# Decoder layer with experts: pads of one block per expert, written between the row blocks, and the late plan in three pieces

**Profiler page.** How to read it: one execution, slowest core, us unless ns; L and a number is a source line. 1 busy time by engine, 2 the same in 40 slices (tenths; PEclk the granted TensorE clock), 3 DMA queues, 4 the chain that set the end, 5 groups by cost and what they waited for, 6 DMA issues and landing times.

```text
span 722.5 us, 14811 instructions
## 1 busy us (share of the span) xinstructions
PE 612.6 (85%) x5571; PEld 442.3 (61%) x5571; DVE 468.4 (65%) x877; ACT 290.0 (40%) x535; POOL 298.0 (41%) x339
## 2 busy tenths in 40 slices
PE   1389999999999999999999999999973579999700
PEld 0256576776767767667676776766652368888500
DVE  2555577777877778777787777885552274555345
ACT  3341643535536455454553635434310123334214
POOL 1223132433365553655535553332111366766524
PEclk9666999999999999999999999999965599999955
DMA  8300300122033524425244141064299645555295
GB/s 277 106 24 19 117 24 16 35 86 87 24 145 105 202 73 153 155 95 203 70 156 156 35 144 29 12 231 170 103 430 400 248 133 158 174 155 177 104 338 207
DMA packets 40807, 100.64 MB, mean 139 GB/s; under 512 B 16377, under 2 KB 16762, under 8 KB 37378
## 3 DMA queue, kind: packets, MB, share of 16 engines
q1 hardware_dynamic: 33954, 67.76, 27.8%
q0 software_dynamic: 5632, 15.16, 6.1%
q10 hardware_dynamic: 1152, 16.78, 5.7%
HBM read 64.48 MB, written 43.58 MB: 150 GB/s over the span
## 4 chain that ended last, share of the span: by engine, by line
PE 72%; POOL 9%; DVE 5%; DMA 4%; issue 3%; ACT 2%; SPq 1%; ACTq 0%; POOLq 0%
PE banks L238 15%; PE banks L240 14%; PE banks L239 14%; POOL w_landing L738 5%; PE banks L1086 4%; PE banks L1122 4%; PE banks L1096 3%; DMA xs<-xg_rows 2%; POOL xg_rows L755 2%; PE banks L1106 2%; PE banks L1353 2%; PE banks L1192 2%; PE banks L1116 2%; PE banks L1112 2%; PE banks L1199 2%
## 5 line engine op out<-in xcount | busy, mean ns | idle before, releaser
L826 DVE TENSOR_REDUCE row_max<-banks 100x16 fp32r<-100x1600 f32 x32 | 58.3, 1821 | 18.3 <-PE banks L1106 18.3
L238 PE MATMUL banks<-w_qkv_hi,xT_hi 128*100 128x512 f32 (+1 forms) x128 | 46.1, 360 | 15.9 <-ACT route_r L500 15.9
L238 PE MATMUL banks<-ew,xsT_hi 128*128 x128 | 54.3, 424 | 3.8 <-issue 3.7
L882 DVE RECIPROCAL recip<-banks 128x400 f32<-128x400 f32 x16 | 42.5, 2658 | 17.4 <-PE banks L1192 17.4
L731 POOL TENSOR_TENSOR k_parts<-qk,k_parts 100x128 fp32r<-100x128 f32 x32 | 17.5, 567 | 87.7 <-ACT k_parts L500 87.7
L240 PE MATMUL banks<-ew,xsT_lo 128*128 x128 | 51.6, 403 | 0.0
L239 PE MATMUL banks<-ew,xsT_hi 128*128 x128 | 51.4, 401 | 0.0
L644 ACT ACTIVATE probs<-banks 100x800 f32<-100x800 f32 x64 | 50.0, 836 | 2.1 <-PE banks L1116 1.1
L670 ACT ACTIVATE ys<-ys,gate 128x512 f32<-128x512 f32 x32 | 23.2, 724 | 66.4 <-DVE ys L1064 58.2
L722 POOL TENSOR_TENSOR rot_c<-qk,cos_t 100x640 f32<-100x640 f32 x16 | 25.5, 1592 | 56.2 <-DVE qk L907 37.7
L786 POOL DMA_INDIRECT yt_rows<-ys,target x32 | 31.3, 978 | 39.5 <-ACT ys L670 38.6
(11 more groups left out here) (229 smaller groups left out, 1695.3 us busy)
## 6 DMA issues: line engine op xcount, KB each, us to landing
ew_rows<-w_landing SPq DMA_DIRECT2D x16, 1024.0 KB, 5.4
ew<-ew_rows ACTq DMA_DIRECT2D x8, 2048.0 KB, 21.5
xs<-xg_rows SPq DMA_DIRECT2D x32, 264.0 KB, 2.8
w_landing<-in_w_exp SPq DMA_DIRECT2D x8, 1024.0 KB, 5.3
xg_rows<-in_blank SPq DMA_DIRECT2D x8, 792.0 KB, 15.7
xT_in<-in_xT SPq DMA_DIRECT2D x16, 200.0 KB, 4.2
xin<-in_x SPq DMA_DIRECT2D x16, 200.0 KB
first<-yt_rows SPq DMA_DIRECT2D x12, 256.0 KB, 5.7
```

The lines of the kernel that those rows point to most:

```text
L238: nc.tensor.matmul(out, a_hi, b_hi, start=first, stop=False)
L826: return v.reduce_max(dst, scores4.rearrange("q s (j k) -> q s j k", j=J), AX_X)
L882: v.reciprocal(xrecip[:], G[0][:, 0:XC * T]).then_inc(xrecip_done, 1)
```

**Starting point.**

| what | before |
|---|---|
| median of 3 runs | 728.75 us (724.55 to 729.51) |
| the profiled execution, its own time | 724.26 us |
| its span in the profile | 722.5 us |
| TensorE busy | 612.6 us (85%) |
| VectorE busy | 468.4 us (65%) |
| ScalarE busy | 290.0 us (40%) |
| GpSimd busy | 298.0 us (41%) |
| bytes moved by DMA | 100.64 MB, mean 139 GB/s |

**Task.**

```python
x = _layernorm(x + attn(x))              # 32 query heads, 8 key heads, rotary positions
x = _layernorm(x + xattn(x, ctx_512))    # causal, 16 heads
logits = einsum('td,ed->te', x, gate_w)  # 8 experts
top_w, top_i = top_k(logits, 2)
gates[t, top_i] = softmax(top_w)
y = einsum('td,edo->eto', x, expert_w) + expert_b
x = _layernorm(x + einsum('te,eto->to', gates, y))
```

**Modification.** A pad now has one block for each expert. It begins behind the rows of all 16 batches, so its address is known only when all counts are: the product that gives the addresses (`FILLED`) moves from the attention part to `count_all`, and the copy of it (`fill_at`) to the head of the late plan. SyncE writes two pads after each of the row loads 6, 7, 8 and 9, and the scatters of the last two batches wait for no pad. `plan_late` is cut into `plan_sizes`, `plan_ends` and `plan_late`, run by VectorE after blocks 3, 4 and 5.

```diff
-PADS = 3 * BLK
+PADS = BLK
+PAD_AT = 6
...
-                sp.wait_ge(fill_ready, 2)
-                for e in range(E):
+                def pad(e):
                     row = sp.value_load(fill_at[:, e:e + 1], min_val=0, max_val=SPARE - PADS)
                     sp.dma_start(xg_rows[bass.ds(row, PADS), :], blank_c).then_inc(padded, 16)
...
                     load_rows(i)
+                    if i == PAD_AT:
+                        sp.wait_ge(fill_ready, 2)
+                    if PAD_AT <= i < PAD_AT + E // 2:
+                        pad(2 * (i - PAD_AT))
+                        pad(2 * (i - PAD_AT) + 1)
...
-                    if e >= SAFE:
-                        pool.wait_ge(padded, 16 * E)
...
                         dve.wait_ge(fill_done, 1)
-                        v.tensor_copy(fill_at, FILLED[0:1]).then_inc(fill_ready, 1)
                         v.tensor_scalar(settled, SETTLED[0:1], 1.0 - BLK, None, ALU.add).then_inc(fill_ready, 1)
...
-                    dve.wait_ge(fill_ready, 2)
+                    dve.wait_ge(fill_ready, 1)
...
-                def plan_late():
-                    late = slice(EARLY, NBLK)
+                late = slice(EARLY, NBLK)
+
+                def plan_sizes():
                     dve.wait_ge(fill_done, 2)
+                    v.tensor_copy(fill_at, FILLED[0:1]).then_inc(fill_ready, 1)
...
                     v.scalar_tensor_tensor(jump[:, E:], spare_used[:, 0:E], float(-BLK), jump[:, E:], ALU.mult, ALU.add).then_inc(plan_step, 1)
+
+                def plan_ends():
                     dve.wait_ge(plan_step, 17)
...
                     v.tensor_tensor(passed[:], passed[:], jump.unsqueeze(1).to_broadcast([1, LATE, 2 * E]), ALU.mult)\
                         .then_inc(plan_step, 1)
+
+                def plan_late():
                     dve.wait_ge(plan_step, 21)
...
                     if i == 3:
+                        plan_sizes()
+                    if i == 4:
+                        plan_ends()
+                    if i == 5:
                         plan_late()
...
-                            mm(FILLED, everyone[0:KR], counts[0:KR], start=True, stop=True)
                             mm(SETTLED, everyone[0:T], counts[0:T], start=True, stop=True).then_inc(fill_done, 1)
-                            pe.wait_ge(fill_ready, 2)
+                            pe.wait_ge(fill_ready, 1)
...
                 def count_all():
                     pe.wait_ge(counted, B + 1)
+                    mm(FILLED, everyone[0:KR], counts[0:KR], start=True, stop=True)
                     mm(TOTAL, everyone[0:T], counts[0:T], start=True, stop=True).then_inc(fill_done, 1)
```

**Predicted.** The prediction took the DMA engines, not TensorE, to bound the kernel where the change acts. Its terms, -13.5 - 3 + 1 = -15.5 us, led from 728.75 to about 713 us, range 707 to 720.

**Outcome.** The kernel now needs 1.6% less time.

| what | before | after |
|---|---|---|
| median of the runs | 729.13 us (724.55 to 736.11, 4 runs) | 714.66 us (712.56 to 722.36, 4 runs) |
| the profiled execution, its own time | 724.26 us | 712.56 us |
| its span | 722.5 us | 710.8 us |
| last product of the attention part to first product of a row block (the turn) | 550.86 to 570.93: 20.07 us | 552.50 to 559.56: 7.06 us |
| first product of a row block to the start of the last sum (the row blocks) | 570.93 to 681.54: 110.61 us | 559.56 to 670.11: 110.55 us |

The ratio of the times is 0.9839 (95% interval 0.9803 to 0.9875): the kernel is 1.6% faster. Some executions of a kernel take about 1% longer at a lower granted clock (736.11 us here); the ratios of this document leave them out, and one experiment, whose profiled execution is of that kind, is read in its row blocks alone.

A forecast was written before the change was run, and what follows sets the result against it.

The forecast's parts named there:

- The term of the turn: Before the first row blocks: taking 6.5 MB of pads out of this stretch saves 13.5 us, capped at 14.1 us.
- The opposite case: First row blocks: weights hold rows until about 569, returned pads starve blocks some 5 us; end near 734; no separate chance.
- The term of the plan: In the row blocks: the late plan in three pieces mostly fits VectorE's slack, saving 3 us of a 3.75 us stop.
- the price of the pads among the row blocks: After four row loads: 2.2 MB of pads, about 5 us of DMA, hidden by three row buffers, charged 1 us.

**Why the prediction was right, and which term was not.**

**What made the kernel faster.** Eight pads of 792 KB, 6.5 MB, shared the DMA engines with the experts' weights just ahead of the first row loads, and TensorE waited for those rows. With the pads cut to 264 KB and moved behind the first rows, the turn, from the last product of the attention part to the first product of a row block, fell from 20.07 to 7.06 us, by 13.0 us; nothing else of the kernel became shorter. Eight writes of the old size put back there, for which nothing waited, brought the turn back to 20.05 us and the kernel to 726.12 us, 1.0027 of before. So the bytes are the cause, and not the wait of the last scatters for the pads, which also went.

They did it by way of the weights. In the kernel before, the pads had landed by 558.67 us, but the weights, put off by them (1.34 MB of them moved from 540 to 550 us, in the kernel after 4.34), were still coming: from 560 to 565 us they took 1.77 MB and the row loads 0.23 MB, and the second rows, for which TensorE waited, came at 569.72 us. In the kernel after, no weight was moved any more from 555 us on.

**The term of the turn held.** The prediction took the pads' bytes over the measured rate (15.7 us), saw that an undisturbed row load caps the saving at 14.1 us, and took 13.5, on the condition that the weights alone would have drained by then; 13.0 was measured, and they had. With writes of a third of the size put back the turn was 11.49 us. Both steps of the dose, 4.43 us for 2.16 MB and 8.56 us for 4.33 MB, are 2.0 us per MB, a little under the 2.4 us that the mean rate of 414 GB/s gives. By the same dose the smaller size alone would have brought about 8.6 us, the move the other 4.4. The opposite case was that the weights, and not the pads, hold back the rows until about 569 us. The weights did stand beside the rows to the last, but only because the pads had delayed them.

The Trainium skill's page "DMA: Bandwidth & Descriptors", section "Where 436 GB/s comes from", works out 435.2 GB/s for the 16 ports through which a core's DMA engines reach SBUF. It says too that transfers between HBM and SBUF are bound lower, at about 358 GB/s. The traces agree with the first figure and not with the second: before, 425 GB/s at a share of about 1.0, and in the kernel after the weights alone moved 4.34 MB from 540 to 550 us, 434 GB/s.

**The term of the plan was right alone and gone in the sum.** The prediction took 3 us for a plan in three pieces. With the split made alone, in the kernel before, the row blocks, from their first product to the start of the last sum, took 106.57 us and not 110.61: 4.0 us. In the changed kernel they took 110.55 us with the split and 110.24 us with the plan in one piece: nothing.

**The step that failed is the price of the pads among the row blocks.** The prediction charged 1 us, since 2.2 MB of traffic spread over 13 us would hide behind three row buffers. Beside the split plan they cost 4.0 us (106.57 to 110.55), as much as the split had won. They were priced by their bytes, and their bytes hardly matter there: with pads of 8 KB, 1/33 of the bytes, the row blocks still took 110.0 us. What they cost is the time of the queue that also issues the row loads. SyncE stood 4.1 us for the pads' addresses, then spent about 2 us on each pair, so that row loads left it 4.37 us apart while a block takes TensorE 3.2 us. Three buffers hide a late landing; they did not hide a queue that is slower than the blocks. With one pad behind each of eight loads, no row load stopped TensorE and the row blocks took 108.3 us.

A stop also cost more than its length. In the changed kernel TensorE stood 2.60 us for a row load at row block 6; then the granted clock was 0.52, its lower level, from 586.0 to 589.2 us, and a block took 5.35 us, 2.1 more than the others. With one pad a load TensorE stood 1.34 us, and the clock stayed at 1.00.

**The adding failed too.** Beside the plan in one piece the pads cost nothing that shows (110.61 us without them, 110.24 with them), for both stops fall on the same blocks. The gain of the plan and the price of the pads could not be added as if each stood alone.

So of the predicted 13.5 + 3 - 1 = 15.5 us the two stages gave 13.0 + 4.0 - 4.0 = 13.0 us. The ratio of the measured times, 0.9839 (0.9803 to 0.9875), is 9 to 14 us of 729. The predicted 713 us against the measured 714.66 us is near for two reasons: the large term was right in its mechanism, and the 3 us that were missed on the pads are small, and by luck lessened by the 1 us that the split won beyond its forecast.

**What stays open.** With one pad a load the row blocks are still 1.7 us longer than with the split alone and no pads among them; behind the first block it is 1.2 us. A piece of the plan stops TensorE there for 1.34 us, but one does so for 1.01 us in the other kernel too, and no run tells how much of the rest is the pads. Each length of the row blocks comes from one trace: the first block alone, which the change does not touch, took 4.8 to 6.3 us, and one run with the row blocks of the changed kernel took 112.31 us for them. So a difference of under 2 us between two of these lengths shows little.

**What to carry to other kernels.**

Where a transfer that needs nothing yet shares the DMA engines with one that the next stage waits for, count its bytes: here each MB ahead of the first row load cost 2.0 us, whether or not anything waited for it, and by that rate cutting the transfer to a third was worth 8.6 of the 13.0 us before it was moved at all. When work is moved into a steady stage, price it on the queue that issues it, not only on the engines that move it: waits and issues in one queue add up, and the sum per step must stay below the step: here 4.37 us against 3.2. Two stops that fall on the same blocks hide each other, as the plan and the pads did here, so what one is worth is measured with the other gone.

**What the runs showed of the hardware.**

A DMA from DRAM to DRAM with an address from a register took SyncE 0.52 to 0.62 us of issue, whether it carried 264 KB or 8 KB; a row load took 0.34 to 0.37 us, and the load of an address into a register 0.26 to 0.73 us.

Two queues that were both busy got as good as the same number of packets, not of bytes: from 560 to 565 us of the kernel before, 124 packets and 1.77 MB of weights beside 125 packets and 0.23 MB on the queue of the row loads.

A VectorE operation of one partition that takes 0.45 us elsewhere (`passed`, 1x288) took 2.22 us where GpSimd was at work on `ys`. VectorE and GpSimd in the changed kernel, from its timeline (start us, us, engine, line, operation):

```profile
578.88 2.22 DVE L1029 TENSOR_TENSOR passed<-w_landing 1x288 f32<-1x288 f32 x1
...
579.47 1.31 POOL L770 TENSOR_TENSOR ys<-xs,w_landing 128x512 f32<-128x512 f32 x1
...
581.13 0.45 DVE L1032 TENSOR_TENSOR passed_by<-passed,w_landing 1x288 f32<-1x288 f32 x1
```

It ends 0.3 us after GpSimd's sum does, as it did with 2.23 us in the runs with one pad a load and with pads of 8 KB. The Trainium skill's page "SBUF — State Buffer", section "Who interferes with whom", says that a VectorE instruction with two inputs in SBUF contends with a GpSimd instruction that reads SBUF. This trace agrees with it, but no run took GpSimd's sum away, and the start of that sum is recorded 0.14 us after the operation would have ended with its 0.45 us. A plan cut into pieces does not get rid of this: the piece that meets GpSimd is still 1.8 us longer.
